# The loop over head pairs in a new order, and the third key chunk projected behind the first cross attention's last values

## The chip, the cores and the metric

The kernel runs on one core of one Trainium2 chip. The metric is the device time in microseconds (us). A core has five engines that run their own instruction lists and meet only through semaphores: TensorE (PE, matrix products), VectorE (DVE), ScalarE (ACT), GpSimd (POOL) and SyncE (SP), which here only issues transfers. Matrix products write PSUM, which has eight banks of 512 columns; VectorE and ScalarE read them from there.

## The reference

Two layers of a perceiver decoder refine 64 query rows `x` (64x128) with a context of 6272 rows of 128. Each of the six steps adds to `x` a function of its layer norm:

```
x = x + L0_xattn(ln(x), ctx, ctx)   # one head of 128, softmax over 6272 keys
x = x + L0_attn(ln(x))              # 16 heads of 8, rotary, causal
x = x + L0_ffn(ln(x))               # expert choice over groups of 32 rows
x = x + L1_xattn(ln(x), ctx)        # 16 heads of 8 over 6272 keys, with a relative position bias
x = x + L1_attn(ln(x))              # 8 heads of 128, rotary, causal
x = x + L1_ffn(ln(x))               # 64 experts, 8 of them per row, and a shared one
```

In `L1_xattn` the keys and values are `ctx @ Wkv`, the scores are `q.k + bias`, and `out = softmax(scores) @ v @ Wo`. In `L1_attn` each head's `v` goes through `w_av` and then `w_ao`; the product of these two weight matrices depends on no row of `x`.

## The kernel before, in words

All orders are written out by hand: each engine's function lists its instructions, and `ready(name)` semaphores tie them together. There is no scheduler.

**The head of the kernel.** The first cross attention (TensorE lines 467 to 547) scores 6272 keys in seven steps (`s0_ps`, lines 483 to 493), VectorE takes maxima of the first three steps and makes the exponent's bias (`first_maxima`, `exp_bias(0)`), ScalarE takes exponentials (line 934), TensorE turns them (`turn_probs`) and multiplies them with the context (`probs_times_ctx`).

**Units that fill gaps.** The keys and values of the second cross attention are made in units: a "k" unit projects a chunk of 512 keys (line 457), which ScalarE copies out as bf16 (line 924), VectorE subtracts (line 1050), ScalarE copies (line 905) and GpSimd subtracts (line 345), so that three bf16 parts stand for each key. A "v" unit projects 256 values, a "b" unit makes bias tiles. The table `SLOTS` says which units stand in which slot, and `fill(slot)` stands in TensorE's, ScalarE's and VectorE's list. Where no unit is left, `keep_clock(n, bank)` multiplies zeros (n products of 512 columns), whose results nobody reads.

**The loop.** The second cross attention runs over eight pairs of heads (`hp`) and 13 chunks of keys (`g` or `n`). For each pair TensorE makes the scores twice: `max_scores(hp, n)` (line 685) with queries on the partitions, whose maxima VectorE takes (line 1306), and, with the negated maximum as three extra rows of the queries, `scores_t(hp, g)` (line 712) with keys on the partitions, which ScalarE turns into exponentials (line 977). `probs_values` (line 728) multiplies these with the values, in three blocks per pair (`VALUES_AT`, at g = 1, 5, 9). The maxima run ahead: at (hp, g) TensorE makes chunk 6 + g of pair hp + 1, or from g = 7 on chunk g - 7 of pair hp + 2. Three PSUM banks hold the scores for VectorE, three those for ScalarE. When VectorE has a pair's 13 maxima, five small operations (lines 1315 to 1323) give the negated maximum in three bf16 parts, `turn_max` (line 698, at `TURN_AT`) makes a row of them on TensorE, VectorE copies it into the queries (`max_row`, line 1286), and `scores_t` of that pair can start. `keep_output` (line 1291) takes a pair's summed values, `output_rows` on TensorE (line 736) turns them and `output_rows` on VectorE (lines 1296 and 1298) divides by the sum.

**Behind the loop.** `value_output_weights` (line 744) multiplies `w_av` and `w_ao` for the next attention, eight products between the last pair's steps, which VectorE copies out (line 1333). Then follow the output projection, the layer norm with `transpose_xn(4)`, and the remaining two steps.

## Time and profile before

| | |
|---|---|
| time, median of 3 runs (lowest to highest) | 201.87 us (201.72 to 202.18) |
| the profiled execution: its own time | 202.17 us |
| its span, first to last instruction | 200.3 us |
| busy: PE, PEld, DVE, ACT, POOL | 186.8, 120.2, 136.0, 97.8, 26.2 us |
| granted TensorE clock | full speed (1.00) in all 40 slices |
| bytes moved | 33.84 MB |

PE is TensorE's products, PEld its weight loads, which overlap them. "Busy" says little of what bounds a kernel whose engines hand work to each other; that is read from the timelines, in which a bracket like `[0.59 <-ACT k_parts L924]` tells how long the engine had been idle and whose result ended it. Times in a timeline are microseconds from the start of the span: first the start of a group of like instructions, then the time from its start to its end; the last instruction's pipeline latency is in it, so the next instruction can start before that end.

### The profile page before, as it was taken

The page shows a single profiled execution, that of the slowest core. Times are in us where ns is not written, and L with a number is a line of the kernel's source. Part 1 is how long each engine was busy: PE and PEld are TensorE (multiplying, and loading weights), DVE is VectorE, ACT ScalarE, POOL GpSimd, SP SyncE. Part 2 cuts the span into 40 slices and gives each one's busy share as a digit, 9 for nine tenths or more (in the row PEclk, how much of TensorE's full clock was granted, in tenths as well). Part 3 has the DMA queues.
Part 4 walks back from the last instruction along what each step waited for, and adds up shares of the span by engine and source line. Part 5 has one row for each costly group of instructions (what it writes and reads, how often), then busy time and mean ns, then how long its engine had stood idle before and what let it go on. Part 6 is the DMA issues. An engine that isn't in the chain of part 4 may idle for free.

```text
span 200.3 us, 5481 instructions
## 1 busy us (share of the span) xinstructions
PE 186.8 (93%) x2264; PEld 120.2 (60%) x2264; DVE 136.0 (68%) x378; ACT 97.8 (49%) x203; POOL 26.2 (13%) x38
## 2 busy tenths in 40 slices
PE   7998999989989899999999999999999998988993
PEld 2465864334648587466858676767677863344372
DVE  1588546867645559899898989898983134764931
ACT  3246205565544465267565656566668550200940
POOL 2170011747542100000000000000000001201000
PEclk9999999999999999999999999999999999999999
DMA  6999999175957667767986159950000000000000
GB/s 216 417 322 290 373 429 389 24 229 195 259 225 180 235 175 206 207 171 241 371 216 186 52 152 305 422 244 3 2 3 3 0 3 0 0 3 0 0 3 7
DMA packets 15288, 33.84 MB, mean 169 GB/s; under 512 B 2064, under 2 KB 8528, under 8 KB 14481
## 3 DMA queue, kind: packets, MB, share of 16 engines
q1 hardware_dynamic: 15120, 33.37, 51.5%
q8 instruction: 18, 0.29, 0.6%
q10 hardware_dynamic: 144, 0.13, 0.3%
q14 instruction: 6, 0.05, 0.1%
HBM read 28.64 MB, written 4.85 MB: 167 GB/s over the span
## 4 chain that ended last, share of the span: by engine, by line
PE 58%; DVE 26%; issue 7%; ACT 6%; POOL 1%; POOLq 0%; DVEq 0%; ACTq 0%
DVE mx L1306 11%; PE PS L728 9%; PE PS L712 8%; PE PS L685 6%; PE PS L462 5%; PE PS L457 4%; PE PS L422 4%; PE PS L516 3%; PE PS L864 2%; DVE cols L1090 2%; PE PS L504 1%; PE PS L744 1%; DVE bias_tiles L1050 1%; ACT ctxN L999 1%; PE PS L615 1%
## 5 line engine op out<-in xcount | busy, mean ns | idle before, releaser
L977 ACT ACTIVATE f<-PS 128x512 f32<-128x512 f32 (+1 forms) x104 | 52.9, 574 | 31.8 <-PE PS L712 30.9
L1306 DVE TENSOR_REDUCE mx<-PS 128x1 f32<-128x512 f32 (+1 forms) x104 | 62.9, 653 | 7.3 <-PE PS L685 6.2
L422 PE MATMUL PS<-zeros 128*128 128x512 bf16 x93 | 27.6, 411 | 1.1 <-POOL ones_row L349 1.1
L728 PE MATMUL PS<-f,v_ones 128*17 128x128 f32 x784 | 27.5, 274 | 0.1
L728 PEld LDWEIGHTS PS<-f,v_ones 128*17 128x17 f32 x784 | 20.2, 97 | 4.8 <-issue 3.2
L712 PE MATMUL PS<-q_stacked,k_parts 99*128 99x128 bf16 x196 | 19.6, 219 | 1.2 <-DVE q_stacked L1286 0.9
L712 PE MATMUL PS<-q_stacked,ctxN 99*128 99x128 bf16 x196 | 19.7, 219 | 0.9 <-DVE q_stacked L1286 0.6
L337 POOL TENSOR_TENSOR rstd<-vareps,first_sb 64x1 f32<-64x1 f32 x6 | 3.3, 546 | 121.0 <-DVE vareps L402 111.8
L685 PE MATMUL PS<-k_parts,q_stacked 96*128 96x512 bf16 (+1 forms) x52 | 18.8, 369 | 0.0
L685 PE MATMUL PS<-ctxN,q_stacked 96*128 96x512 bf16 (+1 forms) x52 | 18.0, 369 | 0.6 <-DVE mx L1306 0.2
L712 PEld LDWEIGHTS PS<-q_stacked,ctxN 99*128 99x128 bf16 x196 | 13.4, 97 | 7.4 <-issue 2.7
L712 PEld LDWEIGHTS PS<-q_stacked,k_parts 99*128 99x128 bf16 x196 | 13.7, 97 | 6.5 <-DVE q_stacked L1286 2.3
L422 PEld LDWEIGHTS PS<-zeros 128*128 128x128 bf16 x93 | 8.8, 106 | 11.7 <-issue 6.1
L345 POOL TENSOR_TENSOR k_parts<-bias_tiles,k_parts 128x512 bf16<-128x512 f32 (+1 forms) x13 | 14.0, 1098 | 10.2 <-ACT k_parts L905 10.2
L462 PE MATMUL PS<-weight_sb,ctxT 128*128 128x128 f32 x98 | 14.4, 283 | 0.0
L924 ACT ACTIVATE k_parts<-PS 128x512 bf16<-128x512 f32 (+1 forms) x13 | 7.4, 568 | 13.4 <-PE PS L457 13.4
L462 PEld LDWEIGHTS PS<-weight_sb,ctxT 128*128 128x128 f32 x98 | 12.6, 191 | 1.9 <-issue 0.4
L457 PE MATMUL PS<-ctxT,wk_turned 128*128 128x512 f32 (+2 forms) x30 | 13.6, 551 | 0.0
L918 ACT ACTIVATE v_ones<-PS 128x256 f32<-128x256 f32 (+1 forms) x25 | 9.4, 379 | 8.1 <-PE PS L462 7.3
L905 ACT ACTIVATE k_parts<-bias_tiles 128x512 bf16<-128x512 f32 (+1 forms) x13 | 7.7, 600 | 4.9 <-DVE bias_tiles L1050 4.9
L1050 DVE TENSOR_TENSOR bias_tiles<-PS,k_parts 128x512 f32<-128x512 f32 (+1 forms) x13 | 8.1, 652 | 0.6 <-ACT k_parts L924 0.6
L516 PE MATMUL PS<-ctxN,scratch 128*64 128x128 f32 x50 | 6.7, 279 | 0.7 <-DVE scratch L1110 0.7
(287 smaller groups left out, 260.0 us busy)
## 6 DMA issues: line engine op xcount, KB each, us to landing
f<-f_dram SPq DMA_DIRECT2D x2, 2048.0 KB, 13.8
ctxT<-ctx_t_dram SPq DMA_DIRECT2D x5, 512.0 KB, 7.1
ctxN<-ctx_n_dram SPq DMA_DIRECT2D x5, 512.0 KB, 7.3
ctxT<-up_dram SPq DMA_DIRECT2D x2, 1024.0 KB, 7.8
scratch<-down_dram SPq DMA_DIRECT2D x2, 1024.0 KB, 9.3
k_rows<-k_parts SPq DMA_DIRECT2D x3, 640.0 KB, 6.2
k_parts<-k_rows SPq DMA_DIRECT2D x12, 144.0 KB
k_rows<-k_parts SPq DMA_DIRECT2D x3, 512.0 KB, 6.2
```

The costliest lines, as they stand in the source:

```text
L345: gp.tensor_tensor(out=part_dst(i, 2), in0=as_part(rest(i)[0:lanes(i, 2)], i), in1=part_dst(i, 1)[0:lanes(i, 2)], op=ALU.subtract).then_in ...
L422: pe.matmul(PS[:, bank, :], zeros[:, :], zeros[:, :].unsqueeze(1).to_broadcast([128, 4, 128]), start=True, stop=True)
L457: mm = pe.matmul(PS[:, bank, lo:hi], wk1[:, :], CT[:, c + lo:c + hi], start=True, stop=True)
L462: mm = pe.matmul(PS[:, bank, i * 128:i * 128 + 128], CT[:, t * 128:t * 128 + 128], we("wkv1")[:, D:2 * D], start=True, stop=True)
L516: mm = pe.matmul(PS[0:64, bank, 0:D], PT0[:, k % 3, i * 128:i * 128 + 64], CN[:, t * 128:t * 128 + 128], start=(k in (0, FIRST_STEPS) and ...
L685: mm = pe.matmul(PS[:, bank, 0:w], Q6[0:KR, hp * 128:hp * 128 + 128], k6[hp % STACKS][0:KR, c:c + w], start=True, stop=n > 0)
L712: mm = pe.matmul(PS[:, bank, i * 128:i * 128 + 128], k6[hp % STACKS][0:KR + ONES, t * 128:t * 128 + 128], Q6[0:KR + ONES, hp * 128:hp * 12 ...
L728: mm = pe.matmul(PS[32 * i:32 * i + 17, 6 + hp % 2, 0:128], VX[:, 4 * g + i, hp, :], Pr[:, k % PROB_SLOTS, i * 128:i * 128 + 128], start=( ...
L918: ac.activation(VX[:, 2 * n:2 * n + w // 128, :, 0:16].rearrange("p t h d -> p (t h) d"), PS[:, bank, 0:w].rearrange("p (t d) -> p t d", d ...
L977: ac.activation(Pr[:, k % PROB_SLOTS, 0:w], PS[:, MAX_BANKS + k % ST_BANKS, 0:w], ACT.Exp).then_inc(ready("probs"), 1)
L1050: ve.tensor_tensor(out=as_part(rest(i)[0:p], i), in0=as_part(PS[0:p, bank, 0:w], i), in1=part_dst(i, 0), op=ALU.subtract).then_inc(ready(" ...
L1306: ve.tensor_reduce(mx1[:, b, n:n + 1], PS[:, k % MAX_BANKS, 0:w], X, ALU.max).then_inc(ready("part_max"), 1)
```

## The change

There are six edits.

1. The unit of the third key chunk leaves slot `s2`, ahead of the first cross attention's scores, for a new slot `a0` behind its last values, where TensorE had `keep_clock(4, 7)`. ScalarE and VectorE take it there too. GpSimd's third subtraction moves behind the second layer norm's.
2. `output_rows` goes in batches of 4, 3 and 1 pairs (`ROW_BATCHES`), no longer pair by pair; VectorE's part of a batch is three operations.
3. `turn_max` stands at g = 9 behind the block of values, no longer at g = 10 behind chunk 3 of the next pair's maxima, and VectorE's `max_row` behind chunk 2 instead of chunk 3.
4. The units of slots `m0` to `m5` stand one step later among the first pair's maxima.
5. `value_output_weights` leaves the last pair for the place of `keep_clock(8, 3)` behind the output projection, and ScalarE copies its result instead of VectorE.
6. The queries are masked first (in f32, from PSUM) and then split into three parts, no longer split and then masked: five VectorE operations in a row instead of four and three.

```diff
-SLOTS = {"s0": "k", "s1": "k", "s2": "k", "a1": "h", "a2": "t", "a3": "kk", "b0": "v", "b1": "vk", "b2": "k", "b3": "kk", "b4": "h",
+SLOTS = {"s0": "k", "s1": "k", "a0": "k", "a1": "h", "a2": "t", "a3": "kk", "b0": "v", "b1": "vk", "b2": "k", "b3": "kk", "b4": "h",
          "b5": "tk", "b6": "kb", "c1": "b", "c2": "v", "c3": "v", "c4": "v", "c5": "bv", "c6": "v", "c7": "vvv",
...
 VALUES_AT = {1: (-5, 0), 5: (0, 4), 9: (4, 8)}
-ROWS_AT, TURN_AT = 5, 10
+ROWS_AT, TURN_AT = 5, 9
+ROW_BATCHES = [(0, 4), (4, 7), (7, 8)]
...
             next(powers)
-            low_parts(0, len(SLOT_UNITS["s0"] + SLOT_UNITS["s1"] + SLOT_UNITS["s2"]))
+            low_parts(0, 2)
             gp.memset(BT[0:3 * NEAR_KEYS, 0, 1, :], 0.0).then_inc(ready("near_id"), 1)
...
             next(powers)
+            low_parts(2, 3)
             gp.wait_ge(ready("rope0"), 1)
...
             early = sum(u in SPLIT_OF for u in range(SLOT_UNITS["b5"][0]))
-            low_parts(len(SLOT_UNITS["s0"] + SLOT_UNITS["s1"] + SLOT_UNITS["s2"]), early)
+            low_parts(3, early)
             next(powers)
...
             mm.then_inc(ready("qb0_ps"), 1)
-            fill("s2")
             pe.wait_ge(ready("qk0"), 2)
...
                 wait_ctx(pe, a, w)
-                if k >= 4:
+                if 4 <= k < 6:
                     pe.wait_ge(ready("part_rest"), k - 3)
...
                               start=True, stop=True).then_inc(ready("m0_col_ps"), 1)
-            keep_clock(4, 7)
+            fill("a0")
             pe.wait_ge(ready("u0"), 3)
...
                 if hp >= 2:
-                    pe.wait_ge(ready("o_rows"), hp - 1)
+                    pe.wait_ge(ready("o_acc"), hp - 1)
+                if hp == ROW_BATCHES[0][1] + 1:
+                    pe.wait_ge(ready("o_rows"), 1)
                 pe.transpose(PS[96:96 + ONES, 6 + hp % 2, 256:320].bitcast(BF16), nmp[:, hp % 2, 0:ONES], bc("bident"))\
...
-            def output_rows(hp):
...
-                pe.wait_ge(ready("o_acc"), hp + 1)
-                pe.matmul(PS[:, 6 + hp % 2, 128:145], oacc[:, hp, :], co("sumsel"), start=True, stop=True).then_inc(ready("o_rows_ps"), 1)
+            def output_rows(n):
...
+                a, b = ROW_BATCHES[n]
+                pe.wait_ge(ready("o_acc"), b)
+                for i, hp in enumerate(range(a, b)):
+                    mm = pe.matmul(PS[:, 6 + (b - 1) % 2, 128 + 17 * i:145 + 17 * i], oacc[:, hp, :], co("sumsel"), start=True, stop=True)
+                mm.then_inc(ready("o_rows_ps"), 1)
...
                     pe.wait_ge(ready("wattn_in"), 64)
-                    pe.wait_ge(ready("part_max"), NC * PAIRS)
-                pe.matmul(PS[:, h % 2, (h // 2) * 128:(h // 2) * 128 + 128], WAVT[:, h * 128:h * 128 + 128],
+                pe.matmul(PS[:, 2 + h % 2, (h // 2) * 128:(h // 2) * 128 + 128], WAVT[:, h * 128:h * 128 + 128],
                           WAO[:, h * 128:h * 128 + 128], start=True, stop=True).then_inc(ready("wvo_ps"), 1)
...
                 max_scores(0, n)
-                if n % 2 == 0 and n < 12:
-                    fill(f"m{n // 2}")
+                if n % 2 == 0 and n >= 2:
+                    fill(f"m{n // 2 - 1}")
                 if n >= 11:
...
                         max_scores(*divmod(k, NC))
-                    if g == ROWS_AT and hp >= 1:
-                        output_rows(hp - 1)
-                    if g == TURN_AT and hp + 1 < PAIRS:
-                        turn_max(hp + 1)
+                    if g == ROWS_AT:
+                        for n, (_, b) in enumerate(ROW_BATCHES):
+                            if b == hp:
+                                output_rows(n)
                     if g in VALUES_AT:
...
                                 probs_values(*divmod(NC * hp + k, NC))
-                    if hp == PAIRS - 1 and 1 <= g <= H1:
-                        value_output_weights(g - 1)
+                    if g == TURN_AT and hp + 1 < PAIRS:
+                        turn_max(hp + 1)
             for g in range(8, NC):
                 probs_values(PAIRS - 1, g)
-            pe.wait_ge(ready("wvo"), 2)
+            pe.wait_ge(ready("part_max"), NC * PAIRS)
             keep_clock(1, 3)
-            output_rows(PAIRS - 1)
+            output_rows(2)
             keep_clock(2, 3)
-            pe.wait_ge(ready("o_rows"), PAIRS)
+            pe.wait_ge(ready("o_rows"), 3)
             pe.transpose(PS[:, 0, 0:128], on1[:, :], ident).then_inc(ready("o1T_ps"), 1)
...
-            keep_clock(8, 3)
+            for h in range(H1):
+                value_output_weights(h)
             transpose_xn(pe, 4)
-            keep_clock(1, 3)
+            keep_clock(1, 6)
             pe.wait_ge(ready("xnT"), 5)
...
+            pe.wait_ge(ready("wvo"), 2)
             for e in range(2):
...
             ac.activation(col[:, 22:24], col[:, 20:22], ACT.Exp, scale=float(D) ** -0.5).then_inc(ready("w0"), 1)
+            fill("a0")
             fill("a1")
...
+            for e in range(2):
+                ac.wait_ge(ready("wvo_ps"), H1 - 1 + e)
+                ac.activation(WVO[:, e * 512:e * 512 + 512], PS[:, 2 + e, :], ACT.Copy).then_inc(ready("wvo"), 1)
             ac.wait_ge(ready("vw_ps"), 1)
...
             ve.tensor_copy(col[:, 0:1], PS[:, 3, 0:1]).then_inc(ready("qk0"), 1)
-            for n in range(3):
+            for n in range(2):
                 fill(f"s{n}")
...
             def first_maxima(k):
...
+            fill("a0")
             residual(1, 2)
-            fill("a1")
             fill("a2")
-            normalise(ve, 1)
+            normalise(ve, 1, between=lambda: fill("a1"))
             fill("a3")
...
             ve.wait_ge(ready("q1_ps"), 1)
-            ve.tensor_copy(q1p[:, 0, :], PS[:, 0, 0:T]).then_inc(chain, one())
-            settle()
-            ve.tensor_tensor(out=q1r[:, 0, :], in0=PS[:, 0, 0:T], in1=q1p[:, 0, :], op=ALU.subtract).then_inc(chain, one())
-            settle()
-            ve.tensor_copy(q1p[:, 1, :], q1r[:, 0, :]).then_inc(chain, one())
-            settle()
-            ve.tensor_tensor(out=q1p[:, 2, :], in0=q1r[:, 0, :], in1=q1p[:, 1, :], op=ALU.subtract).then_inc(chain, one())
-            settle()
...
-            for part in range(3):
-                ve.tensor_tensor(out=q1m[:, part, :].rearrange("p (a t) -> p a t", a=2), in0=bcast(q1p[:, part, :], 2),
-                                 in1=co("qmask").rearrange("p (a t) -> p a t", a=2), op=ALU.mult).then_inc(ready("q1_masked"), 1)
+            ve.tensor_tensor(out=q1f[:, 0, :].rearrange("p (a t) -> p a t", a=2), in0=bcast(PS[:, 0, 0:T], 2),
+                             in1=co("qmask").rearrange("p (a t) -> p a t", a=2), op=ALU.mult).then_inc(chain, one())
+            settle()
+            ve.tensor_copy(q1m[:, 0, :], q1f[:, 0, :]).then_inc(ready("q1_masked"), 1)
+            ve.wait_ge(ready("q1_masked"), 1)
+            ve.tensor_tensor(out=q1f[:, 1, :], in0=q1f[:, 0, :], in1=q1m[:, 0, :], op=ALU.subtract).then_inc(chain, one())
+            settle()
+            ve.tensor_copy(q1m[:, 1, :], q1f[:, 1, :]).then_inc(ready("q1_masked"), 1)
+            ve.wait_ge(ready("q1_masked"), 2)
+            ve.tensor_tensor(out=q1m[:, 2, :], in0=q1f[:, 1, :], in1=q1m[:, 1, :], op=ALU.subtract).then_inc(ready("q1_masked"), 1)
             ve.wait_ge(ready("q6_ps"), 1)
...
-            def output_rows(hp):
...
-                ve.wait_ge(ready("o_rows_ps"), hp + 1)
-                ve.reciprocal(col[:, 40:41], PS[:, 6 + hp % 2, 144:145]).then_inc(chain, one())
+            def output_rows(n):
...
+                a, b = ROW_BATCHES[n]
+                rows = PS[:, 6 + (b - 1) % 2, 128:128 + 17 * (b - a)].rearrange("p (n c) -> p n c", c=17)
+                o = on1[:, a * 16:b * 16].rearrange("p (n c) -> p n c", c=16)
+                ve.wait_ge(ready("o_rows_ps"), n + 1)
+                ve.reciprocal(col[:, 40:40 + b - a], rows[:, :, 16]).then_inc(chain, one())
                 settle()
-                ve.scalar_tensor_tensor(out=on1[:, hp * 16:hp * 16 + 16], in0=PS[:, 6 + hp % 2, 128:144], scalar=col[:, 40:41],
-                                        in1=co("h2mask"), op0=ALU.mult, op1=ALU.mult).then_inc(ready("o_rows"), 1)
+                if b - a == 1:
+                    ve.scalar_tensor_tensor(out=on1[:, a * 16:b * 16], in0=rows[:, 0, 0:16], scalar=col[:, 40:41],
+                                            in1=co("h2mask"), op0=ALU.mult, op1=ALU.mult).then_inc(ready("o_rows"), 1)
+                    return
+                ve.tensor_tensor(out=o, in0=rows[:, :, 0:16], in1=col[:, 40:40 + b - a].unsqueeze(2).to_broadcast([128, b - a, 16]),
+                                 op=ALU.mult).then_inc(chain, one())
+                settle()
+                ve.tensor_tensor(out=o, in0=o, in1=bcast(co("h2mask"), b - a), op=ALU.mult).then_inc(ready("o_rows"), 1)
...
                     ve.tensor_reduce(mx1[:, b, n:n + 1], PS[:, k % MAX_BANKS, 0:w], X, ALU.max).then_inc(ready("part_max"), 1)
-                    if n == 0 and hp >= 3:
-                        output_rows(hp - 3)
-                    if n == 3 and hp >= 2:
+                    if n == 0 and hp == ROW_BATCHES[0][1] + 2:
+                        output_rows(0)
+                    if n == 2 and hp >= 2:
                         max_row(hp - 1)
...
                     max_row(0)
-            output_rows(PAIRS - 3)
             max_row(PAIRS - 1)
             keep_output(PAIRS - 2)
-            output_rows(PAIRS - 2)
-            for e in range(2):
-                ve.wait_ge(ready("wvo_ps"), H1 - 1 + e)
-                ve.tensor_copy(WVO[:, e * 512:e * 512 + 512], PS[:, e, :]).then_inc(ready("wvo"), 1)
+            output_rows(1)
             keep_output(PAIRS - 1)
-            output_rows(PAIRS - 1)
+            output_rows(2)
             ve.wait_ge(ready("o1T_ps"), 1)
```

On TensorE, in the first cross attention, from the first projected chunk (L457, `wk_turned`) to the first scores (L488, L492). Before:

```order
L457 MATMUL PS<-ctxT,wk_turned 128x512
L473 MATMUL PS<-xnT,first_sb 128x64
L457 MATMUL PS<-ctxT,wk_turned 128x512
L476 MATMUL PS<-q0T,first_sb 128x64
L478 MATMUL PS<-first_sb,q0T 64x1 x2
L457 MATMUL PS<-ctxT,wk_turned 128x512
L488 MATMUL PS<-ctxT,qk 64x128
L488 MATMUL PS<-ctxT,qk 64x512
L492 MATMUL PS<-ctxT,qk 64x512
```

Now:

```order
L458 MATMUL PS<-ctxT,wk_turned 128x512
L474 MATMUL PS<-xnT,first_sb 128x64
L458 MATMUL PS<-ctxT,wk_turned 128x512
L477 MATMUL PS<-q0T,first_sb 128x64
L479 MATMUL PS<-first_sb,q0T 64x1 x2
L488 MATMUL PS<-ctxT,qk 64x128
L488 MATMUL PS<-ctxT,qk 64x512
L492 MATMUL PS<-ctxT,qk 64x512
```

The third projected chunk no longer stands ahead of the scores.

On TensorE, in a middle pair, from the block of values at g = 9 (L728, now L730) to the next pair's first transposed scores (`q_stacked,k_parts`); L685 is a chunk for the maxima, L698 (now L700) is `turn_max`. Before:

```order
L728 MATMUL PS<-f,v_ones 17x128 x16
L712 MATMUL PS<-q_stacked,ctxN 128x128 x4
L685 MATMUL PS<-k_parts,q_stacked 128x512
L698 MATMUL PS<-bconst_sb,nm_parts 3x128
L712 MATMUL PS<-q_stacked,ctxN 128x128 x4
L685 MATMUL PS<-k_parts,q_stacked 128x512
L712 MATMUL PS<-q_stacked,ctxN 128x128
L685 MATMUL PS<-k_parts,q_stacked 128x512
L712 MATMUL PS<-q_stacked,k_parts 128x128
```

Now:

```order
L730 MATMUL PS<-f,v_ones 17x128 x16
L700 MATMUL PS<-bconst_sb,nm_parts 3x128
L714 MATMUL PS<-q_stacked,ctxN 128x128 x4
L685 MATMUL PS<-k_parts,q_stacked 128x512
L714 MATMUL PS<-q_stacked,ctxN 128x128 x4
L685 MATMUL PS<-k_parts,q_stacked 128x512
L714 MATMUL PS<-q_stacked,ctxN 128x128
L685 MATMUL PS<-k_parts,q_stacked 128x512
L714 MATMUL PS<-q_stacked,k_parts 128x128
```

The turn of the maximum stands one step (two groups of products) earlier.

On VectorE, in a middle pair, from the negated maximum's last part (L1323, now L1341) to the copy of its row (L1286, now L1295). Before:

```order
L1323 TENSOR_TENSOR nm_parts<-nm,nm_parts 128x1
L1306 TENSOR_REDUCE mx<-PS 128x1
L1296 RECIPROCAL cols<-PS 128x1
L1298 SCALAR_TENSOR_TENSOR o_rows<-PS,cols,const_sb 128x16
L1306 TENSOR_REDUCE mx<-PS 128x1 x3
L1286 COPY q_stacked<-PS 3x128
```

Now:

```order
L1341 TENSOR_TENSOR nm_parts<-nm,nm_parts 128x1
L1324 TENSOR_REDUCE mx<-PS 128x1 x3
L1295 COPY q_stacked<-PS 3x128
L1324 TENSOR_REDUCE mx<-PS 128x1 x6
L1300 COPY f<-PS 128x128
```

The two operations of `output_rows` and one maximum no longer stand ahead of the copy.

## Rows read from the trace of the kernel before

**Rows 1.** Stages: PE, PEld, DVE, ACT, POOL busy us (instructions), granted clock, DMA.

```profile
103.86:114.07 10.21, 9.89 (x171) 7.17 (x172) 9.19 (x23) 6.58 (x13) 0.00 (x0) 1.00 0.44 125
```

**Rows 2.** Timeline of 8 to 16 us: start, time, engine, line, operation, idle before.

```profile
9.35 1.12 PE L457 MATMUL PS<-ctxT,wk_turned 128*128 128x512 f32 x2
...
9.66 1.29 DVE L1050 TENSOR_TENSOR bias_tiles<-PS,k_parts 128x512 f32<-128x512 f32 x2
...
10.40 0.32 PE L488 MATMUL PS<-ctxT,qk 128*64 128x128 f32 x1
...
11.53 0.69 DVE L1050 TENSOR_TENSOR bias_tiles<-PS,k_parts 128x512 f32<-128x512 f32 x1 [0.59 <-ACT k_parts L924]
...
12.14 1.47 DVE L1090 TENSOR_REDUCE cols<-PS 64x1 f32<-64x128 f32 x3
```

**Rows 3.** Timeline of one pair on VectorE.

```profile
109.75 0.29 DVE L1306 TENSOR_REDUCE mx<-PS 128x1 f32<-128x128 f32 x1 [0.16 <-PE PS L685]
...
110.93 0.68 DVE L1306 TENSOR_REDUCE mx<-PS 128x1 f32<-128x512 f32 x1
...
111.53 0.16 DVE L1296 RECIPROCAL cols<-PS 128x1 f32<-128x1 f32 x1
...
111.88 1.88 DVE L1306 TENSOR_REDUCE mx<-PS 128x1 f32<-128x512 f32 x3
...
113.78 0.23 DVE L1286 COPY q_stacked<-PS 3x128 bf16<-3x128 bf16 x1
```

**Rows 4.** Timeline of the same pair on TensorE.

```profile
108.03 0.29 PE L736 MATMUL PS<-const_sb,f 128*128 128x17 f32 x2
...
109.49 0.22 PE L685 MATMUL PS<-k_parts,q_stacked 96*128 96x128 bf16 x1
...
112.71 0.22 PE L698 MATMUL PS<-bconst_sb,nm_parts 128*3 128x128 bf16 x1
...
113.37 0.38 PE L685 MATMUL PS<-k_parts,q_stacked 96*128 96x512 bf16 x1
...
114.07 0.23 PE L712 MATMUL PS<-q_stacked,k_parts 99*128 99x128 bf16 x1 [0.32 <-DVE q_stacked L1286]
```

**Rows 5.** Timeline of the last pair, 155 to 165 us.

```profile
155.62 0.49 PE L744 MATMUL PS<-ctxT 128*128 128x128 f32 x2
...
156.37 2.10 ACT L977 ACTIVATE f<-PS 128x512 f32<-128x512 f32 x4 [0.98 <-PE PS L712]
...
162.54 1.25 ACT L977 ACTIVATE f<-PS 128x512 f32<-128x512 f32 x3 [0.73 <-PE PS L712]
...
164.32 0.29 DVE L1291 COPY f<-PS 128x128 f32<-128x128 f32 x1 [2.55 <-PE PS L728]
```

**Rows 6.** Instructions on ctxT, 0 to 24 us: ns min/median/max, first and last start.

```profile
L255 SPq DMA_DIRECT2D ctxT<-ctx_t_dram x6: 417/432/602, 1.2 to 3.8; - x6
...
DMA to landing us min/median/max: 4.7/6.7/8.5
```

**Rows 7.** Timeline of 27 to 31 us, TensorE and VectorE.

```profile
27.18 1.04 PE L422 MATMUL PS<-zeros 128*128 128x512 bf16 x4
...
28.15 0.43 PE L539 MATMUL PS<-U,first_sb 128*64 128x129 f32 x2
...
30.80 0.28 DVE L1158 TENSOR_TENSOR x<-PS,first_sb 64x128 f32<-64x128 f32 x1 [0.77 <-PE PS L547]
```

**Rows 8.** Timeline of 67 to 83 us, VectorE and TensorE.

```profile
67.55 0.22 DVE L1268 CAST q_parts<-PS 128x64 bf16<-128x64 f32 x1 [0.53 <-PE PS L651]
...
68.56 0.70 DVE L1278 TENSOR_TENSOR q_masked<-q_parts,const_sb 128x128 bf16<-128x128 bf16 x3
...
74.42 6.06 DVE L1306 TENSOR_REDUCE mx<-PS 128x1 f32<-128x512 f32 x10 [0.48 <-PE PS L685]
...
82.14 0.22 PE L712 MATMUL PS<-q_stacked,ctxN 99*128 99x128 bf16 x1
```

**Rows 9.** Chain of work from 164 us on, share of that stretch by line.

```profile
by line: issue 27.9%; PE PS L864 11.4%; ACT ctxN L999 5.8%; PE PS L852 5.1%; ACT ctxN L994 4.4%; POOL ctxN L377 3.9%; PE PS L871 3.3%; PE PS L805 3.0%; DVE ctxN L1346 1.9%; DVE ctxN L1351 1.9%; PE PS L794 1.8%; POOLq L108 1.6%; DVE x L1158 
```

7 lines of the change are left out of this document (3 added, 4 removed).

## The prediction

> **What bounds the kernel now.** I read the stages first, then the timelines of the stretches that the edits touch. The granted clock is full speed in every slice, so no time is lost there. A middle pair of the loop takes 10.21 us, of which TensorE shows 9.89 busy and VectorE 9.19 [rows 1]. Neither is full; they wait for each other in turn. At the pair's seam VectorE takes the last maximum (109.75), makes the negated maximum, takes the next pair's first maximum (110.93), does `output_rows` (111.53 to 111.88), takes three more maxima and only then copies the row (113.78) [rows 3]. TensorE turned that row at 112.71, made its last chunk for VectorE from 113.37 and waited until 114.07 with the next pair [rows 4]. A product of 512 columns holds TensorE for 0.22 us, so it was free at 113.59: a wait of 0.48 us. In the rest of the pair VectorE waits for TensorE (the 0.16 us before 109.75 is the last such wait) [rows 3]. So each pair has a half led by TensorE and a seam led by VectorE.
>
> In the first cross attention VectorE leads: it subtracts two key chunks from 9.66, waits 0.59 us for the third, subtracts it from 11.53, and starts the maxima at 12.14, although the scores ran from 10.40 [rows 2]. In the last pair there are no maxima; TensorE's weight products and ScalarE's exponentials alternate [rows 5].
>
> **The first cross attention.** Without the third chunk VectorE has its two subtractions done at 9.66 + 1.29 = 10.95. TensorE had spent 9.35 to 10.40 on the chunk [rows 2]; now it starts the scores when the queries are there, about 9.70, so 0.70 earlier. Three maxima take 1.47 us. A step of scores holds TensorE for four products of 0.22 (the first for 0.2), so the third is complete some 2.3 us after the start, at 12.0, and holds its maximum back by 0.1. VectorE ends the three at 12.5 instead of 13.61. Lower bound of the gain 0.70 (TensorE's start alone), upper 12.14 - 10.95 = 1.19; I take 1.15. The exponentials, turns and sums behind them form one chain of the three engines, which moves as a whole. Transfers could hold it: the last piece of `ctxT` is issued at 3.8 and lands at the latest 8.5 us later, 12.3 [rows 6]; the sixth step's second half needs it at 9.7 + 0.2 + 4.5 x 0.87, about 13.8. The context rows follow on the same queue with no wait of TensorE in the trace, margin unknown; that is a rival below.
>
> The chunk's new place is that of four zero products, 27.18 to about 28.10, behind which the stacked product starts (28.15) [rows 7]. A chunk of 512 f32 columns lasts 1.12 us with its latency against 1.04 of the zeros: +0.05. VectorE's subtraction (0.69) falls in the 0.77 us that it waits ahead of the residual at 30.80 [rows 7]; if the cover fails it costs at most 0.3. `fill("a1")` holds only half a chunk, which ends no unit, so its move changes nothing. Sum of this part: **-1.1**.
>
> **The queries.** From 67.55 to 69.26 VectorE splits (four chained operations of 0.22 with gaps of 0.04) and masks (three, 0.70) [rows 8]. Now there are five chained operations of 128 columns. The chained ones stand 0.25 apart at 64 columns; 64 more add 0.07, at the 0.60 us that 512 columns take in a run of maxima [rows 3]. Five of 0.32 make 1.6 instead of 1.71; the casts may cost less. Bounds 0 and -0.4; I take **-0.15**.
>
> **The start of the loop.** Before, VectorE waited between the first maxima, and from 74.42 took ten without a pause until 80.48 [rows 8]. With one slot of value units less ahead of each chunk it starts that run earlier and pauses about 0.1 us between pairs of chunks, ending about 0.7 earlier; but the last value unit now stands behind chunk 12, and ScalarE's copy of it, the bank waits, three new chunks and two zero products follow. Counted on, TensorE's first transposed scores come at about 81.75 instead of 82.14 [rows 8]. Bounds 0 and -0.7; **-0.4**.
>
> **The middle pairs.** TensorE loses the wait of 0.48 and one `output_rows` product, 108.03 to the block of values at 108.25, 0.22 [rows 4]. VectorE loses 111.88 - 111.53 = 0.35 ahead of the row's copy and one maximum of 0.60 there [rows 3], so the row is ready 113.78 - 109.75 = 4.03 less 0.95 = 3.08 us after the last maximum's start, and TensorE's own list from chunk 12 (109.49) to the end of chunk 5 of the next pair (113.59) takes 4.10 [rows 4]. TensorE arrives later than the row: no wait is left. Are VectorE's banks then late? The three maxima behind the copy end 0.35 earlier than before relative to the seam, while TensorE reaches them 0.48 earlier: a margin of some 0.1 us stays. The pair becomes 10.21 - 0.70 = 9.51 us, led by TensorE throughout. The turn itself only changes place, with the exponentials of g = 10 behind it by 0.15 in ScalarE's slack of over 3 us per pair [rows 1]. This holds for pairs 1, 2, 3 and 5: **-2.8**.
>
> Pair 4 carries the batch of four products, 4 x 0.22, and VectorE's batch of three operations (about 0.7, between 0.35 and 0.8) ahead of the turn, which now waits for it: 10.21 - 0.70 + 0.88 + 0.2 = 10.6, **+0.35**. Pair 0 has no `output_rows`; its seam gives **-0.25**, as TensorE's list ends there 0.24 ahead of the row. Pair 6 ends on ScalarE and gives **-0.1**.
>
> **The last pair.** From 155.62 TensorE spent eight products of some 0.28 between the steps [rows 5]. Without them ScalarE goes on at once: four exponentials in 2.10 us, 0.5 each [rows 5]. Laid out from 155.62: S2 to S5 end at 158.1; the batch of three output products (0.7) and four values end at 158.6; S6 to S9 on ScalarE from 159.0 to 161.05; values until 160.8; S10 to S12 on ScalarE from 161.25 to 162.5. Before, the same three began at 162.54 and lasted 1.25 [rows 5]. So VectorE's copy of the sums moves from 164.32 to about 163.1, **-1.2** (bounds -0.6, where the half of the products had hidden behind ScalarE, and -2.2, all eight). Behind the output projection the eight products take the place of eight zero products, equal columns (four passes of 128 against 512), done before the layer norm is; ScalarE's two copies end before the products that read them. 0, at most +0.2.
>
> **Sum.** -1.1 - 0.15 - 0.4 - 0.25 - 2.8 + 0.35 - 0.1 - 1.2 = -5.65. The profiled execution took 202.17 us, 0.3 above the median of the runs, and so would come to 196.5; against the median 201.87 it is 196.2. I predict **196.3 us**, 2.8% less. The likeliest case's own range is 195.2 to 197.6.
>
> **Rivals.**
> - *VectorE sets the middle pairs.* It has 9.19 of 10.21 us busy, and the small gaps between its chained operations are no slack. Then a pair gains only what leaves VectorE, 0.35, and pairs 1, 2, 3, 5 give 1.4 instead of 2.8: 197.7 us. For it: the margin of 0.1 us at the banks. Against: its waits for TensorE of 0.16 and more. The Trainium skill ("Perfetto Trace Analysis", section Identifying the Most-Contended Engine) takes VectorE's occupancy at its word but not that of matmuls, for which it reads the weight loads' busy share. By it, this pair's 7.17 us of weight loads against VectorE's 9.19 make VectorE the engine to relieve, and this rival the forecast. Chance 0.2.
> - *The head gives nothing.* A transfer of context rows lands late and takes the 1.1 us back: 197.4 us. For it: the queue is full in this stretch. Against: no such wait in the trace, and the landing computed above. Chance 0.1.
> - *Slower: the clock falls.* The last pair loses 2.2 us of products and gets gaps of up to 0.4 us in TensorE's work. If TensorE were granted half speed from there on, the products on the chain behind 164 us, which are 11.4 + 5.1 + 3.3 + 3.0 + 1.8 = 24.6% of 36 us or 9 us [rows 9], would last 9 us longer: 205 us. It decides from 5.65 us of such products on. The Trainium skill ("TensorE: Matmul & The Clock Gate", section on what is actually happening) says that the clock is passed by recent activity and halved after idleness. Against: the gaps are shorter than others that the trace has at full clock. Chance 0.03.
> - *No change.* The seams keep their length because the row waits for something else in the new order (the turn behind the values), and the other gains are eaten by it: 201 to 202 us. Chance 0.03.
> - The forecast, with its own sizes: 0.64.
>
> The range must leave out the clock and most of the rest: 194.9 to 198.3 us. Less than 0.2% (0.4 us) is about what a measurement of this kernel cannot tell from no change. Faster: 0.95; within: 0.02; slower: 0.03.
>
> **What would show it.** VectorE's first three maxima over at 12.5; the row of a pair copied ahead of TensorE's last chunk, no wait of TensorE at the seam and 9.5 us between the copies of two rows; 10.6 us once, at pair 4; ScalarE's last three exponentials 2.4 us earlier relative to the pair's start than now is wrong, 1.2 is right; clock 1.00 throughout. Wrong would be: VectorE without a wait in a whole pair, a DMA as releaser ahead of 28 us, or a long wait of the turn at pair 4.

## The result: 198.6 us, 1.7% less, where 2.8% was forecast

| | before | changed |
|---|---|---|
| median (4 runs each) | 201.94 us | 198.59 us |
| ratio, 95% interval | | 0.9833 [0.9813, 0.9854] |
| the profiled execution: own time | 202.17 us | 198.25 us |
| its span | 200.3 us | 196.5 us |
| granted clock | 1.00 | 1.00 |

The kernel is faster, but by 3.35 us and not by 5.6; the time lies outside the range (194.9 to 198.3). The two traces differ by 3.8 us of span, so about 1.9 us of the forecast are missing in the trace itself, and the rest lies between the medians and the profiled executions. A little of the 3.8 is no gain: TensorE's first transposition, ahead of every edit, starts at 6.62 in the trace before and at 6.53 in the changed one. Without these 0.09 us the two differ by 3.7.

Where the 3.8 us are, by events that both traces have (starts, us; minus is earlier):

| event | before | changed | moved so far | forecast |
|---|---|---|---|---|
| first residual (VectorE, `x`) | 30.80 | 29.66 | -1.14 | -1.10 |
| the next layer norm's product (TensorE, `xn` turned) | 33.46 | 33.15 | -0.31 | -1.10 |
| third layer norm's `xn` | 66.03 | 65.73 | -0.30 | -1.10 |
| pair 0's transposed scores | 82.14 | 81.33 | -0.81 | -1.65 |
| pair 1's | 93.65 | 92.41 | -1.24 | -1.90 |
| pair 4's | 124.28 | 121.17 | -3.11 | -4.00 |
| pair 6's | 144.70 | 141.76 | -2.94 | -4.35 |
| pair 7's | 153.68 | 150.85 | -2.83 | -4.45 |
| last pair's sums copied | 164.32 | 160.48 | -3.84 | -5.65 |
| end of the span | 200.3 | 196.5 | -3.8 | -5.65 |

**The head.** The timeline of 9 to 12 us in the changed kernel answers to [rows 2]:

```profile
9.57 0.32 PE L488 MATMUL PS<-ctxT,qk 128*64 128x128 f32 x1 [0.26 <-DVE cols L1094]
...
9.55 1.29 DVE L1060 TENSOR_TENSOR bias_tiles<-PS,k_parts 128x512 f32<-128x512 f32 x2
...
11.78 0.69 DVE L1101 TENSOR_REDUCE cols<-PS 128x1 f32<-128x512 f32 x1 [0.15 <-PE PS L492]
```

The scores start 0.83 us earlier (0.74 without the 0.09 at the start), VectorE has only two subtractions ahead of its maxima and the last of the first three ends at 12.47. That is the forecast's 12.5, and the gain lasts to the first residual. Then it goes. This is the same kernel just behind that residual, VectorE and GpSimd:

```profile
31.93 1.17 DVE L407 TENSOR_SCALAR xn<-x,meanvar,rstd 64x128 f32<-64x128 f32 x1 [0.73 <-POOL rstd L337]
...
31.34 0.55 POOL L337 TENSOR_TENSOR rstd<-vareps,first_sb 64x1 f32<-64x1 f32 x1 [3.26 <-DVE vareps L403]
...
31.86 1.15 POOL L345 TENSOR_TENSOR k_parts<-bias_tiles,k_parts 128x512 bf16<-128x512 f32 x1
```

`xn` is the layer norm's last operation, on 64x128 numbers. In the kernel before it started at 33.07 and took 0.34 us; here it takes 1.17. GpSimd's third subtraction, which the change put right behind `rstd`, runs from 31.86 to 33.01, and `xn` ends at 33.10. Its operands are the same as before. 0.83 us of the 1.14 are gone.

**The middle pairs.** The busy times by stage (columns as in [rows 1]): pair 2, to set beside the pair of [rows 1], then pairs 4, 5, 6 and the last one.

```profile
102.00:111.58 9.58, 9.58 (x170) 6.91 (x170) 8.88 (x21) 6.46 (x14) 0.00 (x0) 1.00 0.68 164
...
121.17:131.91 10.74, 10.61 (x179) 7.93 (x178) 9.17 (x24) 6.53 (x14) 0.00 (x0) 1.00 0.92 381
...
131.91:141.76 9.85, 9.73 (x170) 6.92 (x170) 9.15 (x21) 6.52 (x14) 0.00 (x0) 1.00 0.01 3
...
141.76:150.85 9.09, 8.41 (x160) 6.22 (x160) 6.79 (x17) 6.47 (x14) 0.00 (x0) 1.00 0.01 3
...
150.85:160.48 9.63, 9.06 (x192) 7.07 (x192) 0.89 (x5) 6.99 (x15) 0.00 (x0) 1.00 0.01 3
```

A pair takes 9.59 us, not 9.51. TensorE's busy time fills all of it, but a product's record includes its latency and covers short gaps, so this does not say that TensorE waits for nobody: the timelines show a wait. The seam in VectorE's and TensorE's timelines, to set beside [rows 3] and [rows 4]:

```profile
109.12 1.88 DVE L1324 TENSOR_REDUCE mx<-PS 128x1 f32<-128x512 f32 x3
...
111.03 0.23 DVE L1295 COPY q_stacked<-PS 3x128 bf16<-3x128 bf16 x1
...
109.36 1.07 PE L730 MATMUL PS<-f,v_ones 128*17 128x128 f32 x32
...
110.26 0.22 PE L700 MATMUL PS<-bconst_sb,nm_parts 128*3 128x128 bf16 x1
...
111.59 0.22 PE L714 MATMUL PS<-q_stacked,k_parts 99*128 99x128 bf16 x1
...
112.27 0.39 PE L714 MATMUL PS<-q_stacked,k_parts 99*128 99x128 bf16 x4
...
112.64 0.39 PE L685 MATMUL PS<-k_parts,q_stacked 96*128 96x512 bf16 x1
...
115.72 0.38 PE L685 MATMUL PS<-k_parts,q_stacked 96*128 96x512 bf16 x1
...
116.03 1.07 PE L730 MATMUL PS<-f,v_ones 128*17 128x128 f32 x32
```

The reader is to see three things. The row is copied at 111.03, ahead of TensorE's new pair at 111.59: the wait of 0.48 us is gone. The maxima's chunk at 112.64 starts 0.37 us behind the group ahead of it, where such steps lie 0.22 apart: 0.15 us of a new wait, for a bank that VectorE has not read yet. And between the chunk at 115.72 and the values at 116.03 there are 0.31 us; before, with the `output_rows` product between them, there were 0.45 (118.02 to 118.47).

**Pair 4** carries the batch of four products:

```profile
125.53 0.96 PE L740 MATMUL PS<-const_sb,f 128*128 128x17 f32 x8
...
126.42 1.07 PE L730 MATMUL PS<-f,v_ones 128*17 128x128 f32 x32
...
129.33 1.07 PE L730 MATMUL PS<-f,v_ones 128*17 128x128 f32 x32
...
130.53 0.22 PE L700 MATMUL PS<-bconst_sb,nm_parts 128*3 128x128 bf16 x1
...
132.63 0.39 PE L685 MATMUL PS<-ctxN,q_stacked 96*128 96x512 bf16 x1
...
130.16 0.23 DVE L1317 TENSOR_TENSOR o_rows<-o_rows,const_sb 128x64 f32<-128x64 f32 x1
```

The batch holds TensorE for 0.89 us (125.53 to 126.42). The turn starts 1.20 us behind the start of the values (129.33 to 130.53) instead of 0.90 (109.36 to 110.26): it waits for VectorE's rows, which end at 130.39. In pair 5 the chunk at 132.63 is late again, 0.40 us behind the scores ahead of it (132.23) where 0.14 is usual (111.90 to 112.04), and I read it as VectorE being behind with its banks.

**The last pair**, to set beside [rows 5]:

```profile
156.28 2.06 ACT L984 ACTIVATE f<-PS 128x512 f32<-128x512 f32 x4 [0.98 <-PE PS L714]
...
158.69 1.25 ACT L984 ACTIVATE f<-PS 128x512 f32<-128x512 f32 x3 [0.35 <-PE PS L714]
...
160.48 0.29 DVE L1300 COPY f<-PS 128x128 f32<-128x128 f32 x1 [4.86 <-PE PS L730]
...
163.04 2.05 PE L748 MATMUL PS<-ctxT 128*128 128x128 f32 x16
```

From its start to the copy of the sums it takes 9.63 us, before 10.64 (153.68 to 164.32). The eight weight products (163.04) end at 165.09 and the next layer norm's product starts at 165.19; from the copy of the sums to the end of the span the kernel takes 36.02 us, before 35.98, the same within the rounding of the spans.

### The profile page after: what moved, and what is told of

It reads as the page before. It is cut to its first block, busy times and chain, and to the rows that moved or that the text cites. A ratio compares the mean times of both kernels' runs of the same rounds, so it can differ in the third digit from the quotient of the medians.

```text
span 196.5 us, 5444 instructions
## 1 busy us (share of the span) xinstructions
PE 183.3 (93%) x2252; PEld 118.6 (60%) x2252; DVE 134.1 (68%) x366; ACT 98.3 (50%) x205; POOL 26.2 (13%) x38
## 4 chain that ended last, share of the span: by engine, by line
PE 69%; DVE 15%; issue 7%; ACT 6%; POOL 2%; POOLq 0%; DVEq 0%; ACTq 0%
PE PS L730 12%; PE PS L714 11%; PE PS L685 10%; PE PS L463 5%; PE PS L423 4%; PE PS L458 4%; DVE mx L1324 3%; PE PS L516 3%; PE PS L870 2%; DVE cols L1101 2%; ACT f L984 2%; PE PS L504 1%; ACT ctxN L1009 1%; DVE bias_tiles L1060 1%; PE PS L615 1%
## 5 line engine op out<-in xcount | busy, mean ns | idle before, releaser
L984 ACT ACTIVATE f<-PS 128x512 f32<-128x512 f32 (+1 forms) x104 | 52.3, 576 | 28.6 <-PE PS L714 27.6
L730 PE MATMUL PS<-f,v_ones 128*17 128x128 f32 x784 | 27.5, 274 | 0.1
L423 PE MATMUL PS<-zeros 128*128 128x512 bf16 x81 | 24.6, 414 | 1.1 <-POOL ones_row L349 1.1
L730 PEld LDWEIGHTS PS<-f,v_ones 128*17 128x17 f32 x784 | 20.2, 97 | 5.8 <-issue 3.1
L714 PE MATMUL PS<-q_stacked,k_parts 99*128 99x128 bf16 x196 | 18.9, 219 | 1.0 <-ACT f L984 1.0
L685 PE MATMUL PS<-k_parts,q_stacked 96*128 96x512 bf16 (+1 forms) x52 | 18.8, 370 | 0.0
L685 PE MATMUL PS<-ctxN,q_stacked 96*128 96x512 bf16 (+1 forms) x52 | 18.0, 369 | 0.6 <-DVE mx L1324 0.2
L714 PEld LDWEIGHTS PS<-q_stacked,k_parts 99*128 99x128 bf16 x196 | 13.2, 97 | 6.4 <-issue 2.7
L423 PEld LDWEIGHTS PS<-zeros 128*128 128x128 bf16 x81 | 7.7, 106 | 10.5 <-issue 5.7
L1300 DVE COPY f<-PS 128x128 f32<-128x128 f32 x8 | 2.3, 284 | 7.7 <-PE PS L730 7.7
```

The costliest lines, as they stand in the source:

```text
L423: pe.matmul(PS[:, bank, :], zeros[:, :], zeros[:, :].unsqueeze(1).to_broadcast([128, 4, 128]), start=True, stop=True)
L685: mm = pe.matmul(PS[:, bank, 0:w], Q6[0:KR, hp * 128:hp * 128 + 128], k6[hp % STACKS][0:KR, c:c + w], start=True, stop=n > 0)
L714: mm = pe.matmul(PS[:, bank, i * 128:i * 128 + 128], k6[hp % STACKS][0:KR + ONES, t * 128:t * 128 + 128], Q6[0:KR + ONES, hp * 128:hp * 12 ...
L730: mm = pe.matmul(PS[32 * i:32 * i + 17, 6 + hp % 2, 0:128], VX[:, 4 * g + i, hp, :], Pr[:, k % PROB_SLOTS, i * 128:i * 128 + 128], start=( ...
L984: ac.activation(Pr[:, k % PROB_SLOTS, 0:w], PS[:, MAX_BANKS + k % ST_BANKS, 0:w], ACT.Exp).then_inc(ready("probs"), 1)
```

## The experiments

Each kernel is told by its difference from the changed kernel or the one before. Ratios are to the kernel before, run on the same chip; the experiments stand on four chips, so times of different groups are compared by ratio. The executions of one kernel spread over 1 to 2 us, so intervals are 0.15 to 0.3% wide to either side; the terms of a few tenths are read from the traces, one of each kernel, in which equal pairs of the loop repeat to 0.02 us.

**The changed kernel once more**, beside the next three.

> The changed kernel once more, as a yardstick on the same chip as the next three. If its two traces were typical, the median ratio stays at 0.983 and the profiled span at 196.5 us (within 0.3). If the profiled execution of before was a slow one for its kernel and that of the change a quick one, the profiled times differ by 3.9 us and the medians by about 3.4.

Measured: 198.12 us, ratio 0.9813 [0.9786, 0.9839], span 196.2. From the first residual (29.47) to the end it takes 166.7 us, in the first trace 166.8. The change is worth 3.4 to 4.0 us by medians, and 3.7 and 3.8 by the two traces from the first transposition on (6.53 and 6.33).

**GpSimd's subtraction behind `xn`.**

```diff
             next(powers)
+            gp.wait_ge(ready("xn"), 2)
             low_parts(2, 3)
```

> The changed kernel, with one wait more on GpSimd: its third subtraction for the third key chunk starts behind the layer norm's VectorE operation xn and no longer beside it. Theory 1 (the two collide on SBUF: xn took 1.17 us beside that subtraction and 0.34 without it): xn takes 0.34 again, everything behind it is 0.8 us earlier, the kernel 0.7 to 0.8 us (0.4%) under the changed one, near 197.8 us. Theory 2 (xn was long for a reason of its own, such as a late operand): xn stays at about 1.17 and the time does not move.

Measured: 197.09 us, ratio 0.9763 [0.9739, 0.9787], span 195.2.

```profile
31.53 0.34 DVE L408 TENSOR_SCALAR xn<-x,meanvar,rstd 64x128 f32<-64x128 f32 x1 [0.73 <-POOL rstd L337]
...
31.95 1.16 POOL L345 TENSOR_TENSOR k_parts<-bias_tiles,k_parts 128x512 bf16<-128x512 f32 x1 [0.46 <-DVE xn L408]
```

`xn` takes 0.34 us again. From the first to the second residual the kernel takes 16.99 us (29.26 to 46.25); the changed one took 17.82, the one before 16.99. That is theory 1: the wait moves GpSimd's subtraction, and nothing else, and `xn` is short again.

**The same collision in the kernel before**: a GpSimd instruction that nobody needs behind the same `rstd`. Each of these three kernels was executed once, so only their traces are used.

```diff
             next(powers)
+            gp.tensor_tensor(out=KP[:, 2, 5632:6144], in0=CO[:, 0:512], in1=BC[:, 0:512], op=ALU.subtract).then_inc(ready("near_id"), 1)
             gp.wait_ge(ready("rope0"), 1)
```

> The kernel before, unchanged but for one useless GpSimd subtraction (128x512, f32 minus bf16, as the real ones) right behind the second layer norm's rstd. Nothing reads its result. Theory 1 (VectorE's xn cannot run while GpSimd subtracts): xn, 0.34 us in the kernel before, takes about 1.17, and the span grows from 200.3 by 0.8. Theory 2 (xn was long because of something in the new order): xn stays at 0.34 and the span at 200.3.

With 256 columns in each operand:

> The same with half the columns (128x256). If xn waits for the end of GpSimd's instruction, and that takes some 0.38 us less (the 1.15 us of 512 columns less half of its part that grows with the columns, 0.55 being an op of one column), xn takes 0.8 to 0.9 us. If the two only share the port cycle by cycle, xn takes as long as with 512 columns, or only a little under twice its 0.34 us, about 0.6.

And in its place

```diff
+            gp.memset(KP[:, 2, 5120:6144], 0.0).then_inc(ready("near_id"), 1)
```

> The same place, but a GpSimd memset of 128x1024 bf16 (0.95 us, reads nothing) in place of the subtraction. If it is GpSimd's reads that keep VectorE's xn out, xn stays at 0.34 us. If any GpSimd instruction on SBUF does it, xn takes about 1.0.

The two instructions in each trace, first with 512 columns, then 256, then the memset:

```profile
32.58 1.15 POOL L364 TENSOR_TENSOR k_parts<-const_sb,bconst_sb 128x512 bf16<-128x512 f32 x1
...
32.64 1.17 DVE L407 TENSOR_SCALAR xn<-x,meanvar,rstd 64x128 f32<-64x128 f32 x1 [0.73 <-POOL rstd L337]
```

```profile
32.45 0.66 POOL L364 TENSOR_TENSOR k_parts<-const_sb,bconst_sb 128x256 bf16<-128x256 f32 x1
...
32.51 0.69 DVE L407 TENSOR_SCALAR xn<-x,meanvar,rstd 64x128 f32<-64x128 f32 x1 [0.73 <-POOL rstd L337]
```

```profile
32.50 0.94 POOL L364 MEMSET k_parts<- 128x1024 bf16 x1
...
32.58 0.94 DVE L407 TENSOR_SCALAR xn<-x,meanvar,rstd 64x128 f32<-64x128 f32 x1 [0.73 <-POOL rstd L337]
```

In all three `xn` ends 0.08 or 0.09 us behind the end of GpSimd's instruction: 33.81 against 33.73, 33.20 against 33.11, 33.52 against 33.44. So the end of `xn` follows the end of GpSimd's instruction at all three lengths, and no mere slowing of both explains that; a memset, which reads nothing, does it too. At which point within its 1.17 us `xn` stands still, the records do not show. Of my numbers for 256 columns (0.8 to 0.9) the mechanism was right and the length of GpSimd's instruction guessed too long. From the first to the second residual these kernels take 17.82, 17.33 and 17.60 us, the kernel before 16.99.

The kernel before has the same thing already, on another operation. These are two executions of one line on VectorE, in its exponent's bias, each on one number per partition:

```profile
13.83 0.66 DVE L1098 TENSOR_TENSOR cols<-cols 128x1 f32<-128x1 f32 x1
...
18.10 0.16 DVE L1098 TENSOR_TENSOR cols<-cols 128x1 f32<-128x1 f32 x1
```

The first begins while GpSimd's third subtraction runs (13.33 to 14.48) and ends at 14.49; beside the second GpSimd is idle. In the changed kernel it is GpSimd's second subtraction (12.10 to 13.26) and 0.57 us (12.69 to 13.26), and in pool_later 0.58. ScalarE's first exponentials wait for this bias, so some 0.4 us may be left there; no run tried it.

**Order alone**: the kernel before with edit 3.

```diff
-ROWS_AT, TURN_AT = 5, 10
+ROWS_AT, TURN_AT = 5, 9
...
-                    if g == TURN_AT and hp + 1 < PAIRS:
-                        turn_max(hp + 1)
                     if g in VALUES_AT:
...
+                    if g == TURN_AT and hp + 1 < PAIRS:
+                        turn_max(hp + 1)
...
-                    if n == 3 and hp >= 2:
+                    if n == 2 and hp >= 2:
                         max_row(hp - 1)
```

> The kernel before with edit 3 alone: the turn at g = 9 right behind the values, the row copied behind chunk 2 of the next pair's maxima; output rows stay one by one, the head and the rest as before. From the traces, the turn costs TensorE 0.24 us in its old place (three switches) and 0.05 in the new one, and the row is copied one maximum (0.60) earlier. Theory 1 (TensorE leads the pairs once the seam's wait is gone): a pair takes 10.21 - 0.48 - 0.19 = 9.55 to 9.6 us, five pairs 3.2 us, about 198.8. Theory 2 (VectorE, with its output rows of 0.35 us per pair still there, is then late with its banks): the wait only moves to the maxima behind the seam, a pair gains 0.1 to 0.3 us, all five 1.0, about 200.9.

Measured: 201.00 us, ratio 0.9955 [0.9940, 0.9971]. Pairs take 10.06 us. VectorE and TensorE at a seam:

```profile
112.70 0.23 DVE L1286 COPY q_stacked<-PS 3x128 bf16<-3x128 bf16 x1
...
112.98 0.23 PE L712 MATMUL PS<-q_stacked,k_parts 99*128 99x128 bf16 x1
...
113.31 0.27 PE L712 MATMUL PS<-q_stacked,k_parts 99*128 99x128 bf16 x2
...
113.71 0.39 PE L685 MATMUL PS<-k_parts,q_stacked 96*128 96x512 bf16 x1
...
113.93 0.39 PE L712 MATMUL PS<-q_stacked,k_parts 99*128 99x128 bf16 x4
...
114.30 0.39 PE L685 MATMUL PS<-k_parts,q_stacked 96*128 96x512 bf16 x1
```

TensorE starts the pair at 112.98, right behind the row (done at 112.93), and then waits for banks twice: 0.40 us from 113.31 to 113.71, where 0.11 is usual (110.49 to 110.60 in the kernel of row_on_scalar below), and 0.37 from 113.93 to 114.30, where 0.22 is. That is 0.44 of the 0.48 us back, and the other 0.04 is at 112.98, which follows the group at 112.72 by 0.26 and not 0.22. What stays is 0.15, all from the turn's new place: from the values to the last scores of the old pair TensorE takes 1.99 us (110.67 to 112.66), before 2.14 (111.17 to 113.31). Theory 2: with its output rows VectorE holds TensorE, and the wait only moves.

**Batches alone**: the kernel before with edit 2 (`ROW_BATCHES` and the two `output_rows` of the change, turn and row copy where they were).

```diff
-                    if n == 0 and hp >= 3:
-                        output_rows(hp - 3)
+                    if n == 0 and hp == ROW_BATCHES[0][1] + 2:
+                        output_rows(0)
```

> The kernel before with edit 2 alone: output rows in batches (0,4), (4,7), (7,8); turn and row copy stay in their old places, and so do the head and the rest. Theory (the order alone gave 0.15 us a pair because VectorE was the next to hold TensorE): without VectorE's 0.35 us of rows the row is copied 0.35 earlier, the seam's wait shrinks from 0.48 to 0.13, and TensorE loses one product worth 0.14 between a chunk and a block of values (two switches with the product 0.45, one without 0.31). A pair then takes 10.21 - 0.35 - 0.14 = 9.72 us, 1.95 less in pairs 1, 2, 3 and 5, and pair 4 and the last pair pay some 0.8 and 0.45 for their batches: a net 0.7 to 1.3 us, about 201.0. Rival: TensorE's wait at the seam is set by the turn and not by VectorE's list, and a pair gains only the product, 0.14.

Measured: 201.77 us, ratio 0.9988 [0.9972, 1.0003]: no change that can be told. Pairs 1, 2, 3 and 5 take 9.84 us, 0.37 less; pair 4 takes 11.15, 0.94 more, and the last pair 0.45 more (11.09). I had forecast 0.49 a pair. The four pairs save 1.5 us and the two others take 1.4 back. So the two edits are worth 0.15 and 0.37 a pair alone, 0.52 by addition, and 0.62 together. Most of what the batches win in the pairs is there without the new order, and it is the batches' own price elsewhere that hides it in the time.

**Other batches**: none in the middle of the loop.

```diff
-ROW_BATCHES = [(0, 4), (4, 7), (7, 8)]
+ROW_BATCHES = [(0, 7), (7, 8)]
```

> The changed kernel with the batches of output rows (0,7) and (7,8) instead of (0,4), (4,7), (7,8): no batch in the middle of the loop, seven products in the last pair at g = 5. Theory 1 (pair 4 lost 1.14 us against a pair without a batch because VectorE's rows hold the turn back, and pair 5 another 0.27 that was left over from it): pair 4 takes 9.6 and pair 5 9.6 us, together 1.4 less, and the last pair pays at most 4 x 0.22 = 0.9 for four products more: 0.5 us under the changed kernel. Theory 2 (a batch costs its products wherever it stands, and ScalarE sets the last pair's steps): the loop gains 0.9 and loses 0.9, or the last pair hides them and all 1.4 are won.

Measured: 197.73 us, ratio 0.9793 [0.9768, 0.9819]. Pairs 4 and 5 take 9.59 us each, 1.41 less together; pair 6 takes 9.09 as before; the last pair 10.52, 0.89 more. That is theory 1 (1.4 and 0.9 were expected): the first batch cost 0.80 in products (1.11 us from the chunk at 125.31 to the values at 126.42, less the usual 0.31) and 0.6 in waits of the turn and of the banks behind it.

**The weight products back in the last pair** (edit 5 undone).

```diff
+                    if hp == PAIRS - 1 and 1 <= g <= H1:
+                        value_output_weights(g - 1)
...
-            for h in range(H1):
-                value_output_weights(h)
+            keep_clock(8, 3)
```

> The changed kernel with one edit undone: the eight products of the value and output weights stand between the last pair's steps again, and VectorE copies them out. Theory 1 (they were 1.0 to 1.2 us of the last pair): the last pair is 1.0 us longer and the rest the same, about 199.6 us. Theory 2 (most of the last pair's gain came from the output rows and from ScalarE's start, the products were hidden half): 0.3 to 0.6 us, about 199.0. Theory 3: nothing, since the zero products behind the output projection are then those of before.

Measured: 199.62 us, ratio 0.9879 [0.9858, 0.9899]. The last pair takes 11.09 us, 1.46 more than in the changed kernel; the rest is the same. More than all three expectations: edit 5 was worth 1.46, and the last pair of the kernel before was only 1.01 us longer than the changed one. The difference of 0.45 is what two output products more take at 0.22 each: the batch has three, the kernel before had one there. batches_only, which has these products and the weight products too, agrees: 11.09 us for its last pair.

**Both corrections together**, and **six products in pair 6**.

> Both corrections together: GpSimd's subtraction behind xn, and batches (0,7) and (7,8). If they are independent, their gains add: the changed kernel less 0.8 to 1.0 and less 0.4 to 0.5, near 196.8 us, ratio 0.974.

```diff
-ROW_BATCHES = [(0, 7), (7, 8)]
+ROW_BATCHES = [(0, 6), (6, 7), (7, 8)]
...
+            output_rows(0)
             max_row(PAIRS - 1)
```

> GpSimd's subtraction behind xn, and batches (0,6), (6,7), (7,8): six products in pair 6, whose end ScalarE sets, instead of seven in the last pair, which TensorE sets. Theory 1: pair 6 hides some 0.5 us of the 1.3 us, so this is 0.3 to 0.5 us under the kernel with (0,7). Theory 2: the turn of the last pair's maxima waits for VectorE's rows, as it did in pair 4 (0.8 us where its products are 0.9), and nothing is won against (0,7).

Measured: 197.92 us, ratio 0.9780 [0.9748, 0.9811], and 197.09 us, ratio 0.9763 [0.9741, 0.9784]. In the traces the first has both gains, `xn` 0.34 and pair 4 9.59 us; its median does not show the second. Its executions lie between 196.54 and 198.35 us, its profiled one took 198.29 for a span of 195.5, where the time is mostly 1.8 to 2.1 above the span, and its first transposition starts 0.77 us later than in pool_later. From that transposition to the end the traces take 188.6 us, against 189.1 in pool_later. The second kernel, TensorE in pair 6:

```profile
143.76 1.41 PE L741 MATMUL PS<-const_sb,f 128*128 128x17 f32 x12
...
148.69 0.22 PE L701 MATMUL PS<-bconst_sb,nm_parts 128*3 128x128 bf16 x1
...
150.02 0.22 PE L715 MATMUL PS<-q_stacked,k_parts 99*128 99x128 bf16 x1 [0.50 <-ACT f L985]
```

Pair 6 takes 10.61 us instead of 9.09, and the last pair 9.17 instead of 10.52: 0.17 worse in sum. ScalarE's wait hid nothing of the batch, and the turn at 148.69 stands 1.18 us behind its values (147.51) where 0.90 is usual. Theory 2. The medians of the two cannot be told apart.

**The row's copy on ScalarE**, on top of both corrections.

```diff
-                    if n == 2 and hp >= 2:
-                        max_row(hp - 1)
...
-            max_row(PAIRS - 1)
...
                 ac.activation(Pr[:, k % PROB_SLOTS, 0:w], ...
+                hp, g = divmod(k, NC)
+                if g == TURN_AT and hp + 1 < PAIRS:
+                    ac.wait_ge(ready("nm_row_ps"), hp + 2)
+                    ac.activation(Q6[96:96 + ONES, (hp + 1) * 128:(hp + 2) * 128],
+                                  PS[96:96 + ONES, 6 + (hp + 1) % 2, 256:320].bitcast(BF16), ACT.Copy).then_inc(ready("nm_row"), 1)
```

> The kernel of rows_7_1_later, with the copy of each pair's row of maxima on ScalarE, which waits there anyway (0.9 us idle behind its exponential of g = 9), and no longer on VectorE between the maxima. Theory 1 (the 0.15 us by which TensorE waits for a bank at each seam is VectorE's 0.27 us for that copy): the wait goes, a pair takes 9.44 us instead of 9.59, six pairs 0.9 us less, near 195.9 us. Theory 2 (the wait comes from VectorE's five small operations and stays): no gain, or a loss if ScalarE's copy delays the exponential of g = 10.

Measured: 196.85 us, ratio 0.9732 [0.9705, 0.9759], span 193.8. ScalarE and TensorE at the seam:

```profile
109.11 0.27 ACT L989 ACTIVATE q_stacked<-PS 3x128 bf16<-3x128 bf16 x1 [0.58 <-PE PS L701]
...
110.82 0.39 PE L715 MATMUL PS<-q_stacked,k_parts 99*128 99x128 bf16 x4
...
111.04 0.38 PE L686 MATMUL PS<-k_parts,q_stacked 96*128 96x512 bf16 x1
```

The copy fills a wait of ScalarE's, the chunk at 111.04 starts 0.22 behind the group ahead of it, and pairs take 9.41 us, pair 6 8.90: 0.18 less each. Theory 1: the 0.15 us were VectorE's; the other 0.03 I cannot place.

**Fewer zero products at the start.** A part of the spread has its place before any edit: the 14 zero products that TensorE multiplies until the first data are there. In the traces of the kernel before, of pool_later, and of rows_7_1_later:

```profile
1.13 5.56 PE L422 MATMUL PS<-zeros 128*128 128x512 bf16 x14 [1.13 <-POOL ones_row L349]
```

```profile
1.14 4.75 PE L424 MATMUL PS<-zeros 128*128 128x512 bf16 x14 [1.14 <-POOL ones_row L349]
...
6.12 0.27 PE L415 MATMUL PS<-first_sb,xn 64*128 64x64 f32 x1 [0.23 <-DVE xn L408]
```

```profile
1.13 5.83 PE L424 MATMUL PS<-zeros 128*128 128x512 bf16 x14 [1.13 <-POOL ones_row L349]
...
6.89 0.27 PE L415 MATMUL PS<-first_sb,xn 64*128 64x64 f32 x1
```

The first `xn` is ready at 6.0 to 6.2 in these three; the turn of it starts at 6.12, 6.62 or 6.89, as the zeros have it. The zeros differ by when their pace changes. At first they start 0.43 us apart in every trace, later 0.22: the 0.43 ends at 4.10 in pool_later and at 5.80 in the kernel before. Two to one is what TensorE's two clock levels (1.2 and 2.4 GHz) would give, but the granted clock in these rows is 1.00 throughout, so that this is the clock is not shown, nor what sets the moment of the change.

```diff
-            keep_clock(14, 0)
+            keep_clock(12, 0)      (and 10 in the second)
```

> The kernel of row_on_scalar with 12 zero products instead of 14 at the very start. In the traces 14 of them take 4.75 to 5.83 us from 1.13 us on (about 0.4 us each, where a product of 512 columns later takes 0.22), so they end between 5.9 and 7.0 us, while the first layer norm is ready at 6.0 to 6.1. Theory 1 (their overrun is the spread between executions): 12 of them end at 5.3 to 6.2, the first transposition always starts near 6.1, the runs lie within 0.5 us of each other, median 196.1 to 196.4 instead of 196.85. Theory 2 (the products are what brings TensorE to full rate, and two fewer delay that by as much): the overrun moves to the products behind, and neither median nor spread change.

> The same with 10. Theory 1: no better than 12, since 12 already end in time; the same median within 0.3 us. Theory 2: TensorE waits from 5.2 to 6.1 us and multiplies slowly behind that, 0.5 us and more are lost against 12.

Measured, on the kernel of row_on_scalar (196.85 us): with 12, 196.24 us, ratio 0.9727 [0.9701, 0.9754], still 195.6 to 197.4; with 10, 195.75 us, ratio 0.9705 [0.9685, 0.9725], four of five runs between 195.61 and 195.83 and one at 196.76. The kernel with 14 had 0.9732 [0.9705, 0.9759] on another chip: the three intervals overlap, and no gain is shown. The traces show none either, for the turn begins at 6.31 with 14, at 6.36 with 12 and at 6.40 with 10. Theory 1 (the zeros' overrun is the spread) is therefore not shown: 12 still took 5.30 us and kept the spread, and with 10 it was smaller in five executions but for the one at 196.76, which stays unexplained. Theory 2's slower products behind fewer zeros are not there: from the turn to the copy of `qk` all three traces take 2.61 or 2.62 us. In the trace with 10 the zeros end at 5.16 and the turn waits for `xn`, VectorE and TensorE:

```profile
4.59 0.29 DVE L400 BATCH_NORM_STATS2 stats<-first_sb 64x6 f32<-64x128 f32 x1 [3.52 <-DMA first_sb<-first_dram]
...
6.40 0.27 PE L415 MATMUL PS<-first_sb,xn 64*128 64x64 f32 x1 [1.24 <-DVE xn L408]
```

With the zeros out of the way the first transfer sets the start: VectorE's first operation waited for it until 4.59, in the trace of pool_later (turn at 6.12) until 4.31. This kernel has the lowest ratio measured, 3.0% under the one before, against 1.7% for the change; its interval overlaps those of the two above.

## Why the prediction was wrong, step by step

**First cross attention, -1.1.** Right up to the first residual (-1.14, of which 0.09 is the start). The step that failed is a term that the sum does not have: the last sentence of edit 1, that GpSimd's third subtraction moves, was carried at nothing, without a reason. It was set beside VectorE's `xn`, which then took 0.83 us more. That is one step and not the whole miss of 1.85 us, but the largest. In the kernel before GpSimd runs nothing beside an `xn`, but its trace had the price on another operation, the 0.66 us at 13.83 where the same line takes 0.16 at 18.10, and the bound was the subtraction's own length, 1.15 us. The second step that failed is the batch of pair 4, 0.52 short, where the lateness that it leaves in pair 5 was put at nothing (below). The runs pool_later, pool_512, pool_256 and pool_memset show the mechanism from both sides. The Trainium skill says that GpSimd shares its SBUF interfaces with VectorE and that they contend where VectorE runs an instruction in a 2-port mode or with two SBUF inputs ("GPSIMD Engine Reference", section 8, Key points). It says too that f32 `tensor_scalar` from SBUF can run in a 2-port mode ("VectorE: DVE Perf Modes", section on mode 2x_2P). The traces agree that they contend, and show how: `xn`, a `tensor_scalar`, ended 0.08 to 0.09 us behind GpSimd's instruction each time, and the `tensor_tensor` at 13.83 with both inputs in SBUF 0.01 us behind it.

**Queries and start of the loop, -0.15 and -0.4.** Together -0.55; between the third norm's `xn` and pair 0 the traces show -0.51.

**Pair 0, -0.25.** -0.43.

**Pairs 1, 2, 3 and 5, -0.70 each.** -0.62 in the first three. The wait of 0.48 went, as said. The product of `output_rows` was worth 0.14 and not 0.22, because a block of values behind it starts 0.09 late anyway when it follows scores. The turn, which the sum moved at no gain, saved 0.19 in its new place (0.46 between the two score groups around it against 0.22 without, before; 0.05 now). The margin of "some 0.1 us" at the banks was none: a wait of 0.15. -0.48 - 0.14 - 0.19 + 0.15 = -0.66, with 0.04 that I cannot place. The margin and the turn hang together: the prediction took TensorE to be 0.48 earlier at VectorE's banks, with the turn's 0.19 it is 0.67, and a margin of 0.1 becomes a lack of 0.1. The run row_on_scalar shows the wait by itself.

**Pair 4, +0.35.** +0.53, and 0.34 more in pair 5 than its forecast (9.85 against 9.51, of which 0.08 is the usual error): the four products were priced right (0.88, where the traces give 0.80), the wait of the turn at 0.2 (0.30), and what VectorE's lateness costs in the next pair was left out (0.27). rows_7_1 takes all of it away.

**Pair 6, -0.1.** +0.11. The bank wait of 0.15 is there as well, and goes with row_on_scalar (8.90 us). And TensorE's last wait for ScalarE in this pair is 0.50 us (ahead of 150.85), before 0.25 (ahead of 153.68): 0.50 in order_only too, 0.24 in batches_only, so it comes with the turn's new place.

**Last pair, -1.2.** -1.01. weights_back shows two terms inside it, -1.46 for the weight products and +0.45 for the two products that the batch has more.

**Behind the loop, 0.** +0.04, which is within rounding: up to the last residual it is 33.44 us before and 33.45 now.

In sum, from the table: up to the third norm +0.80 (`xn` 0.83, the head itself -0.04), from there to pair 1 -0.14, pairs 1 to 3 +0.23, pairs 4 and 5 +0.52, pair 6 +0.21, the last +0.19, behind it +0.04: 1.85 us, and -5.65 + 1.85 = -3.80, as the traces have it. The other 0.5, between the 3.9 of the two profiled executions' own times and the medians' 3.35, I take for spread: the repetition gave 4.0 by medians.

**The rivals.** "VectorE sets the middle pairs" was the nearest. Its price was wrong for the change as made (0.62 and not 0.35 a pair), but its mechanism was half there: VectorE still held TensorE by the 0.15 at the banks. order_only shows how close it was, since with its rows left in place VectorE's maxima and its row take back the whole wait. The rule of the Trainium skill that I named with it ("Perfetto Trace Analysis", section Identifying the Most-Contended Engine) is not refuted by this: by it VectorE was to be relieved, and the batches, which relieve it and take one product from TensorE, were worth 0.37 a pair alone, the order 0.15. What it does not tell is that the two together give more than VectorE's 0.35. "The head gives nothing" came out in size (0.3 us left of 1.1) and wrong in cause: no transfer was late. The clock stayed at 1.00.

## What to carry to other kernels

When an instruction of GpSimd's is moved, look at what VectorE does beside its new place, and price a collision at up to the whole length of GpSimd's instruction, also where nothing is shared by name. Search the trace of before for an operation that takes longer beside GpSimd than elsewhere: the price can stand there under another name. When two edits free the same seam, measure each alone and both together, pair by pair: 0.15 and 0.37 alone were 0.62 together. A batch that makes a turn or a copy wait costs again in the pair behind it. Zero products ahead of a wait can outlast it, by up to 0.8 us in these traces; whether they make the spread between executions was not shown.

## What the runs showed of the hardware

- VectorE's 64x128 f32 `tensor_scalar` from SBUF to SBUF (0.34 us alone) ended 0.08 to 0.09 us behind a GpSimd instruction that had started 0.06 to 0.08 before it, for lengths of 0.66, 0.94 and 1.15 us, memset included. Its `tensor_tensor` of one column with both operands in SBUF (0.16 us alone) took 0.66 and 0.57 us inside a GpSimd subtraction, and ended 0.01 us or less behind it. VectorE's subtractions that read one operand from PSUM kept their 0.68 us beside GpSimd's (38.19 us in the kernel before, inside GpSimd's 37.65 to 41.03).
- From a bf16 chunk of scores with 512 columns to the f32 products of the values TensorE takes 0.31 us, where the next bf16 scores follow in 0.22. Which difference between the two kinds of product makes the 0.09, no run shows.
- The same 14 zero products took 4.75 to 5.83 us from the same start, at a granted clock of 1.00 in the records, starting 0.43 us apart until 4.10 to 6.2 and 0.22 behind that; ten took 4.03 and twelve 5.30, nearly all at the longer step.
